# A gated delta-rule attention with a spline feed-forward layer: two of the six gate groups of the V blocks move into the block assembly of the inverses

**Profiler page.** How to read it: one execution, slowest core, us unless ns; L and a number is a source line. 1 busy time by engine, 2 the same in 40 slices (tenths; PEclk the granted TensorE clock), 3 DMA queues, 4 the chain that set the end, 5 groups by cost and what they waited for, 6 DMA issues and landing times. The chain is left out here.

```text
span 1047.5 us, 16112 instructions
## 1 busy us (share of the span) xinstructions
PE 904.2 (86%) x5976; PEld 521.4 (50%) x5976; DVE 643.2 (61%) x1463; ACT 486.9 (46%) x1110; POOL 339.5 (32%) x362
## 2 busy tenths in 40 slices
PE   3888489989889989979899888367789999999888
PEld 1453277555576555677465675122334444444333
DVE  5789956677756677656778545269862291390530
ACT  3566435537734447634447644245751170260420
POOL 2476601265811365611365501384240000000000
PEclk9999669989869989879989789677899999999999
DMA  6311100200101100102000001520742102101101
GB/s 202 137 49 41 41 2 21 81 1 1 62 2 62 41 1 1 62 1 82 21 1 1 22 1 41 164 86 1 252 129 71 50 2 81 40 0 40 40 21 41
DMA packets 31566, 52.16 MB, mean 50 GB/s; under 512 B 10235, under 2 KB 14204, under 8 KB 31494
## 3 DMA queue, kind: packets, MB, share of 16 engines
q1 hardware_dynamic: 23550, 31.98, 9.1%
q0 software_dynamic: 4224, 13.37, 4.1%
q10 hardware_dynamic: 3720, 5.85, 1.7%
HBM read 33.36 MB, written 18.41 MB: 49 GB/s over the span
## 5 line engine op out<-in xcount | busy, mean ns | idle before, releaser
L1928 ACT ACTIVATE sg<-pg 128x512 f32<-128x512 f32 x64 | 37.7, 590 | 152.9 <-PE pg L1829 149.0
L2044 DVE SCALAR_TENSOR_TENSOR yr<-pd,yr 128x512 f32<-128x512 f32 x16 | 11.1, 691 | 146.4 <-PE pd L1840 146.4
L1838 PE MATMUL pd<-dw,it 128*128 128x512 f16 x256 | 97.0, 379 | 1.5 <-DVE it L2039 1.5
L1840 PE MATMUL pd<-dw,it 128*128 128x512 f16 x256 | 97.0, 379 | 0.0
L1839 PE MATMUL pd<-dw,it 128*128 128x512 f16 x256 | 97.0, 379 | 0.0
L1738 POOL DMA_DIRECT2D yr<-y_attn x16 | 8.7, 544 | 246.5 <-DMA out<-yr 246.5
L560 PE MATMUL bank<-x_hi,w_hi 128*128 128x512 f16 x192 | 73.8, 384 | 3.2 <-ACT raw L1223 1.7
L560 PE MATMUL bank<-x_lo,w_hi 128*128 128x512 f16 x192 | 73.5, 383 | 0.0
L560 PE MATMUL bank<-x_hi,w_lo 128*128 128x512 f16 x192 | 73.5, 383 | 0.0
L1430 POOL TENSOR_TENSOR rn<-t,mhalf 128x6 f32<-128x6 f32 x16 | 22.6, 1415 | 120.0 <-DVE t L1070 120.0
L560 PE MATMUL bank<-w_hi,x_hi 128*128 128x384 f16 x128 | 43.4, 339 | 20.9 <-ACT gate L1211 12.3
(11 more groups left out here) (252 smaller groups left out, 2353.2 us busy)
## 6 DMA issues: line engine op xcount, KB each, us to landing
xb<-in_x SPq DMA_DIRECT2D x4, 1024.0 KB, 5.5
xr<-in_x SPq DMA_DIRECT2D x16, 256.0 KB, 2.7
y_attn<-xr SPq DMA_DIRECT2D x16, 256.0 KB, 2.9
down_rows<-dn SPq DMA_DIRECT2D x4, 1024.0 KB, 7.9
yr<-y_attn POOLq DMA_DIRECT2D x16, 256.0 KB, 2.9
out<-yr SPq DMA_DIRECT2D x16, 256.0 KB, 2.0
xn_hi<-x_hi POOLq DMA_DIRECT2D x4, 512.0 KB, 3.1
xn_lo<-x_lo POOLq DMA_DIRECT2D x4, 512.0 KB, 4.5
```

Source lines behind the costliest of these rows:

```text
L1838: nc.tensor.matmul(ps[:], it_hi[:, i, tok], dw[:, i, 0, :], start=i == 0, stop=False)
L1840: ins = nc.tensor.matmul(ps[:], it_lo[:, i, tok], dw[:, i, 0, :], start=False, stop=i == IB - 1)
```

**Old kernel.**

- time before, median of 3: 1055.21 us (1054.0 to 1055.59)
- profiled execution, its own time: 1049.16 us
- its span: 1047.5 us
- PE busy: 904.2 us (86%)
- DVE busy: 643.2 us (61%)
- ACT busy: 486.9 us (46%)
- POOL busy: 339.5 us (32%)
- mean granted TensorE clock: 0.902

**Computes.**

```python
q = short_conv(hidden_states @ Wq, conv_wq).reshape(b, t, NUM_HEADS, HEAD_K)
k = short_conv(hidden_states @ Wk, conv_wk).reshape(b, t, NUM_HEADS, HEAD_K)
v = short_conv(hidden_states @ Wv, conv_wv).reshape(b, t, NUM_HEADS, HEAD_V)
...
o = gated_delta_rule(q, k, v, g, beta)          # S = S*exp(g); S += k (v - k S) beta; o = q S
gate = (hidden_states @ Wg).reshape(b, t, NUM_HEADS, HEAD_V)
o = o * jax.lax.rsqrt(jnp.mean(o * o, -1, keepdims=True) + EPS) * norm_weight
o = o * jax.nn.silu(gate)
return o.reshape(b, t, VALUE_DIM) @ Wo          # T = 2048, HIDDEN = 512, 6 heads, 64 / 128 wide
```

**Patch.** Gate groups 6 and 7 (the two of the last chunk) are no longer made in V blocks 4 and 5. Group 6 is made at the head of step k = 1 of the assembly, ahead of V transpose 2, and group 7 at the head of step k = 4, ahead of V transpose 5. ScalarE reads group 6 after it has placed the inverses and before it reads V transpose 2, and group 7 before it reads V transpose 5. The ring's order follows, so V blocks 4 and 5 come next to each other on the two banks. The work is the same.

```diff
     for n in range(NV):
-        ring += [("blk", NQK + n)] + gates[2 + n:3 + n]
-    ring += [("vtr", n) for n in range(NV)]
+        ring += [("blk", NQK + n)] + gates[2 + n:3 + n][:NV - 2 - n]
+    ring += [("vtr", 0), ("vtr", 1), gates[NV]] + [("vtr", n) for n in range(2, NV - 1)] + [gates[NV + 1], ("vtr", NV - 1)]
...
                 for k in range(NCH + 3):
+                    if k in (1, NCH):
+                        gate_products(s, NCH - 1, k // NCH)
                     if 1 <= k < NV - 1:
                         v_transposes(s, k + 1)
...
                     if n == 0:
                         query_sums(s)
-                    gate_products(s, (n + 2) // 2, n % 2)
+                    if n < NV - 2:
+                        gate_products(s, (n + 2) // 2, n % 2)
...
                     v_taps(s, NQK + n)
-                    gates(s, (n + 2) // 2, n % 2)
+                    if n < NV - 2:
+                        gates(s, (n + 2) // 2, n % 2)
...
                 place_inverses(s)
                 for c in range(NCH):
+                    if c in (0, NCH - 1):
+                        gates(s, NCH - 1, c // (NCH - 1))
                     v_tokens(s, c + 2)
```

**Predicted.** Bounds: ScalarE and GpSimd (first stage VectorE's inversion) in the V blocks, then TensorE at half clock. 3.8 to 7.8 us in three stages plus 8 made 19 to 31; less about 5, 15 slower: 1070 us, range 1049 to 1086.

**Outcome.** Slower: a run takes 1.8% more time than it did.

Slower: 1062.18 us against 1049.85 us for the kernel before, run beside it (medians of ten runs each), 12 us more; the ratio is 1.0185, 95% interval 1.0129 to 1.024, which is 19 us more (14 to 25). The ratio compares the fast runs alone, those within 1.5% of the fastest of the same kernel, nine of ten for the change but only five of ten for the kernel before, and so it lies above the 1.0117 of the medians. The profiled execution has a span of 1062.7 us against 1047.5 us, 15 us more. Busy time did not change (PE 904.3 us, DVE 643.3, ACT 486.7, POOL 340.0): TensorE was idle some 15 us longer in all.

The account below looks back on a forecast made before the run.

Parts of the forecast that it names:

- V transpose 3 moves from 281.27 to about 283.1 at full or 285.2 at half clock: Assembly: V transpose 3 waits for group 6's bank, read after the inverses are placed; group 6 costs 1.8 to 3.9 us.
- half-clock branch: Assembly: with group 6 at half clock, V transpose 3 moves to 285.2 and group 6 costs 3.9 us.
- the V blocks hardly gain: V blocks, stages 2 to 4: step 0 starts some 4 us earlier, but GpSimd's additions move up 1 us at best.
- group 7 costs 1.95 us at full or 3.9 us at half clock on TensorE's path: Step 4 of the assembly: group 7 stands on TensorE's own path and adds 1.95 or 3.9 us.
- the first stage takes both whole, some 8 us: First stage: groups 6 and 7 are added whole behind VectorE's inversion, some 8 us.
- The credit of 5 us for the clock: Assembly: the dense groups win back some clock, for which about 5 us is taken off the sum.
- The counter-case of the forecast: Assembly: groups hold full clock, some 15 us of half-clock work per stage shrinks by 6; 1045 us; faster given 0.22.

**Why the prediction was right in its direction and total, and wrong in two of its terms.**

The forecast was 15 us slower, 1070 us against a time of 1055.21, with a range of 1049 to 1086. Measured were 19 us by the ratio of 1.0185 (14 to 25) and 12 us by the medians; 15.5 us can be placed in the traces. That the total came so near is in part luck. Of the 15.5 us, 15.0 were there when V transpose 3 began, ahead of group 7's new place, and 0.5 behind it; the forecast had 1.8 to 3.9 us a stage for group 6, as much again for group 7, and then took 5 us off for the clock.

**The main cause: the place where ScalarE reads gate group 6.** Gate group 6, moved to step 1 of the assembly, occupies one of the two PSUM banks until ScalarE has done the SiLU of V block 5, placed the inverses and read it. V transpose 3 needs that bank, and the SiLU in turn waits for V transpose 2, which stands behind group 6 on TensorE. V transpose 3 came 3.4 us later in each of stages 2 to 4 (4.7 in the first), after a gap of 1.83 us on TensorE, and behind the gap the clock was at 0.50 (1.2 GHz) for steps 2 and 3. With that one read moved ahead of the SiLU, and TensorE's order left as the change has it, the kernel took 0.9936 (0.9891 to 0.9981) of the time of before: the loss was gone, and 7 us more. V transpose 3 then came only 1.2 us earlier than in the change in the second stage; 3.5 us were won behind it, where the clock stood at 0.99 and 0.95. That the gap is what lets the clock fall is not shown. It fell within 1.5 us of the end of the gap in all three kernels that have the gap and reach it at full clock, and with the read moved it fell only after group 7. But in the kernel before it fell to 0.50 at 281.2 us without such a gap, and no run separates the gap from the small matmuls around it.

**Step "V transpose 3 moves from 281.27 to about 283.1 at full or 285.2 at half clock": right.** With the 2.84 us by which this execution ran behind before the assembly taken off, it stood at 284.6, 3.4 us late, 0.6 us less than the forecast for half clock. The half-clock branch held: step 0 came 4.3 us earlier, as foreseen, TensorE then idled 3.52 us for the read of V transpose 0, and group 6 ran at a granted clock of 0.54. Both branches were seen: with group 6 moved alone it ran at full clock and the lateness was 2.0 us; with the wait ahead of group 6 filled by 20 matmuls whose results nobody reads it was also at full clock, and 1.8 us.

**Step "the V blocks hardly gain": true for matmul time, wrong for order.** With 11 of 12 matmuls of groups 6 and 7 left out at their old places the time did not move (0.9993, 0.9962 to 1.0024). But with group 7 alone moved away V transpose 0 came earlier, and with it the SiLU that waits for its buffer; that was worth 2.0 us in each of stages 2 to 4. The same 2 us are in the change (V transpose 0 is read 2.1 us earlier against the inversion), and the chain around group 6 uses them up.

**Step "group 7 costs 1.95 us at full or 3.9 us at half clock on TensorE's path": the term that was wrong.** The way from V transpose 3 to the recurrence took 16.8 us in the change, with group 7 in it, and 16.8 us before, without it; with group 6 moved alone it took 16.1 us, so group 7 cost 0.7 us on this path. Moved alone, it made the kernel faster, 0.9932 (0.9907 to 0.9958). Its twelve dense matmuls begin at half clock, the clock rises while they run (0.51 up to then and 0.99 afterwards), and the rest of the assembly pays them back. But the two groups do not add up: moved on top of group 6, group 7 made the kernel slower, from 1.0081 to 1.0185. In the second stage 1.4 of the 2.1 us of this lie ahead of V transpose 3: with group 7 gone from V block 5 step 0 comes earlier, TensorE idles 3.52 and not 1.32 us before group 6, and group 6 runs at half clock. With both groups moved and only one matmul left in each, the clock stayed at 0.50 through the whole assembly, and the kernel was still 1.0107 of the time of before.

**Step "the first stage takes both whole, some 8 us": over-sized.** It took 5.0 us, of which 4.7 are there at V transpose 3. The time that the groups left free could not be used, as foreseen: TensorE's idle time before step 0 rose from 8.86 to 15.11 us. But with group 6 moved alone this stage lost 4.0 us, so group 7 added 1.0 us and not half of 8.

**The credit of 5 us for the clock** stood for what group 7 gave back, and was too small for its mechanism, as the term of group 7 beside it was too large; the two errors cancel in part. The counter-case of the forecast, in which the dense groups hold the clock through the assembly and the time falls, is what happens once ScalarE's read is out of the way: 0.99 and 0.95 of full clock behind group 6, and 31.9 us in place of 33.2 from the read of gate group 5 to the recurrence.

The Trainium skill, "TensorE: Matmul & The Clock Gate", section "What's actually happening", says that the array runs at 1.2 GHz by default and that recent activity releases it to 2.4 GHz. The traces agree: in the second stage of the change the granted clock fell after the idle 3.52 us, and rose during groups 6 and 7. They also hold a stretch in which TensorE was busy for 8.52 of 8.60 us and the clock stayed at 0.50.

**What to carry to other kernels.**

Before a unit is moved into a stage where engines hand small tiles on, look not at its own length but at who must read its bank, and at what stands ahead of that read in the reader's program; a unit put into a shared ring also changes which read every later unit waits for. A read should stand in its engine's order as early as the data are there: here one read moved was worth 18 us in the traces, more than moving either gate group alone cost or gave. Where the clock of TensorE falls in a stage of small matmuls, dense work that has to be done anyway can cost next to nothing there (0.7 us for group 7's twelve matmuls here), provided no wait follows it. And two moves that are measured one by one need not add up: the first can change the waits and the clock that the second meets.

**What the runs showed of the hardware that was not expected.**

A stretch in which TensorE is busy without a gap can still be at half clock. Before the change the middle of the assembly, made of small 32x32 and 64x64 products in float32 and a transpose in each step, read 4.00 us busy of 4.00 at 0.50, and after it 8.52 of 8.60 us at 0.50; the clock rose to 0.99 in the middle of the same stage while the twelve 128x384 products of group 7 ran. Stretches of the kernel before:

```profile
285.00:289.00 4.00, 4.00 (x84) 3.49 (x84) 1.56 (x6) 1.62 (x5) 0.88 (x2) 0.50 0.38 140
289.00:298.00 9.00, 7.51 (x116) 6.55 (x112) 2.98 (x7) 3.73 (x11) 0.00 (x0) 0.50 0.01 2
```

And work taken out can leave the time where it was: with 22 matmuls fewer per stage the stretch from the read of gate group 5 to the recurrence took 36.4 us and not 36.7, while the clock stayed at 0.50 to the end of the assembly and a wait of 1.30 us came in.
